# Counting edges per node window: one unit of 128 edges per step, in a ring of eight

## What was changed

A step is one unit, so that a window takes only the units that its edges touch: 781 + 160 = 941 instead of 1260. The one-hot tiles lie in a ring of eight slots; VectorE's slot is a constant, TensorE's is worked out in a register for each unit and addresses both operands. TensorE loads the bound of one window at a time. The closing product of zeros goes; ScalarE loads the bound of the window too and waits until that many units have been used. In the setup the tables of unit ids and edges have one unit for a row in place of three.

```diff
+HR = 8
+RT = E // P + NW
@@ setup, GpSimd
             for c in range(RC):
-                for q in range(EU):
-                    for k, ids in enumerate((src_rows, dst_rows)):
-                        pool.indirect_dma_start(er[:, k, c, q * P:(q + 1) * P], None, ids.rearrange("r (h e) -> (r h) e", e=P),
-                                                bass.IndirectOffsetOnAxis(ap=unit_i[:, c, q:q + 1], axis=0)).then_inc(er_in, 16)
+                for k, ids in enumerate((src_rows, dst_rows)):
+                    pool.indirect_dma_start(er[:, k, c, :], None, ids.rearrange("r (h e) -> (r h) e", e=P),
+                                            bass.IndirectOffsetOnAxis(ap=unit_i[:, c:c + 1], axis=0)).then_inc(er_in, 16)
@@ first_unit in place of window_iters
+        def first_unit(eng, w):
+
+            return eng.value_load(win_iter[0:1, bass.ds(w, 1)], min_val=0, max_val=RT)
@@ TensorE
-                iters = window_iters(mybir.EngineType.PE, v)
+                first = first_unit(pe, WG * v)
                 for b in range(WG):
                     w = WG * v + b
+                    past = first_unit(pe, w + 1)
                     ge(pe, win_ev, w - 3)
                     ge(pe, left_past, w - 3)
                     pe.nop(nofuse=True)
-                    pe.matmul(bank[b % 4][:, 0:CW], zero_b[:, 0:P], zero_b[:, :], start=True, stop=False)
-                    with pe.Fori(iters[b], iters[b + 1]) as r:
-                        for q in range(EU):
-                            pe.wait_ge(hot_ready, EU * r + q + 1)
-                            pe.matmul(bank[b % 4][:, 0:CW], hot_lo[:, q, :], hot_key[:, q, :], start=False, stop=False).then_inc(hot_used, 1)
-                    pe.matmul(bank[b % 4][:, 0:CW], zero_b[:, 0:P], zero_b[:, :], start=False, stop=True).then_inc(win_ps, 1)
+                    pe.matmul(bank[b % 4][:, 0:CW], zero_b[:, 0:P], zero_b[:, :], start=True, stop=True)
+                    with pe.Fori(first + 1, past + 1) as r:
+                        at = bass.ds(r & (HR - 1), 1)
+                        pe.wait_ge(hot_ready, r)
+                        pe.nop(nofuse=True)
+                        pe.matmul(bank[b % 4][:, 0:CW], hot_lo[:, at, :].rearrange("p a c -> p (a c)"),
+                                  hot_key[:, at, :].rearrange("p a c -> p (a c)"), start=False, stop=True,
+                                  skip_group_check=True).then_inc(hot_used, 1)
+                    first = past
@@ ScalarE
-                    act.wait_ge(win_ps, w + 1)
+                    past = act.value_load(win_iter[0:1, bass.ds(w + 1, 1)], min_val=1, max_val=RT)
+                    act.wait_ge(hot_used, past)
@@ VectorE
-            for r in range(RT):
-                for q in range(EU):
-                    ge(dve, hot_used, EU * (r - 1) + q + 1)
-                    dve.tensor_scalar(hot_lo[:, q, :], iota_lo[:, :], lo_s[:, q, r:r + 1], None, ALU.is_equal)
-                    dve.tensor_scalar(hot_key[:, q, :], iota_key[:, :], key_s[:, q, r:r + 1], None,
-                                      ALU.is_equal).then_inc(hot_ready, 1)
+            for r in range(1, RT + 1):
+                ge(dve, hot_used, r - HR)
+                dve.tensor_scalar(hot_lo[:, r % HR, :], iota_lo[:, :], lo_s[:, r - 1:r], None, ALU.is_equal)
+                dve.tensor_scalar(hot_key[:, r % HR, :], iota_key[:, :], key_s[:, r - 1:r], None,
+                                  ALU.is_equal).then_inc(hot_ready, 1)
```

More of the change, by code:

```diff
@@ L46 @@
 CW = WIN * NT
-EU = 3
-UNITS = -(-E // (EU * P))
-RT = E // (EU * P) + NW
+HR = 8
+RT = E // P + NW
 RC = -(-RT // P)
@@ L118, in program @@
         win_iter = sb("win_iter", [1, NW + 1], I32)
-        key_r = sb("key_r", [P, EU, RT], FP16)
-        lo_r = sb("lo_r", [P, EU, RT], BF16)
+        key_r = sb("key_r", [P, RT], FP16)
+        lo_r = sb("lo_r", [P, RT], BF16)
         src_ring = sb("src_ring", [P, 2, HCH, G], I32)
@@ L181, in program @@
         unit_f = sb("unit_f", [P, RC], F32, tables)
-        unit_q = sb("unit_q", [P, RC, EU], F32, tables)
-        unit_i = sb("unit_i", [P, RC, EU], I32, tables)
-        er = sb("er", [P, 2, RC, EU * P], I32, tables)
+        unit_i = sb("unit_i", [P, RC], I32, tables)
+        er = sb("er", [P, 2, RC, P], I32, tables)
         compare = ExitStack()
@@ L187, in program @@
         compare.close()
-        eh = sb("eh", [P, RC, EU * P], I32, tables)
+        eh = sb("eh", [P, RC, P], I32, tables)
         tables.close()
@@ L240, in program @@
         wins = ExitStack()
[L241 to L244, removed]
+        hot_lo = sb("hot_lo", [P, HR, P], BF16, wins)
+        hot_key = sb("hot_key", [P, HR, CW], BF16, wins)
+        key_s = sb("key_s", [P, RT], F32, wins)
+        lo_s = sb("lo_s", [P, RT], F32, wins)
         iota_key = sb("iota_key", [P, CW], FP16, wins)
@@ L271, in program @@
             sub_done, wexp_done, wmul_done, own_done, node_ps, node_add, ln_var, ln_sd, x1_ready, hot_ready,
-            hot_used, win_ps, win_ev, gin_in, xs_ready, conv_ps, conv_ev, xt_ps, xt_ev, hid_ps, hid_ev, map2,
+            hot_used, win_ev, gin_in, xs_ready, conv_ps, conv_ev, xt_ps, xt_ev, hid_ps, hid_ev, map2,
             lsm_e, lsm_s, lsm_l, y_ready, out_done, zero_ready, x_zero, iters_bcast, units_ready, src_out, left_made, acc_zero,
@@ L284, in program @@
             "sub_done wexp_done wmul_done own_done node_ps node_add ln_var ln_sd x1_ready hot_ready hot_used "
-            "win_ps win_ev gin_in xs_ready conv_ps conv_ev xt_ps xt_ev hid_ps hid_ev map2 lsm_e lsm_s lsm_l "
+            "win_ev gin_in xs_ready conv_ps conv_ev xt_ps xt_ev hid_ps hid_ev map2 lsm_e lsm_s lsm_l "
             "y_ready out_done zero_ready x_zero iters_bcast units_ready src_out left_made acc_zero tile_hot_ready step_owners left_ready "
@@ L333, in dense_windows @@
             return eng.value_load(counts[0:1, 2:3], min_val=0, max_val=NW - 1) + 1
-        def window_iters(engine, v):
-            return nc.values_load_multi_w_load_instructions(win_iter[0:1, bass.ds(WG * v, WG + 1)], [engine], min_val=0,
-                                                            max_val=RT)[1]
+        def first_unit(eng, w):
+            return eng.value_load(win_iter[0:1, bass.ds(w, 1)], min_val=0, max_val=RT)
         block = ctx.enter_context(nc.Block())
@@ L549, in _ @@
             link(pool.memset(minus_1[:, :], -1.0))
-            link(pool.iota(unit_q[:, :, :], [[0, RC], [1, EU]], base=EU, channel_multiplier=0, allow_small_or_imprecise_dtypes=True))
             pool.sem_inc(fill_ready, 3)
@@ L656, in _ @@
             for k in range(2):
-                for q in range(EU):
[L658 to L661, removed]
+                for c in range(RC):
+                    n = min(P, RT - c * P)
+                    mm = pe.transpose(bank[((3, 4), (0, 1))[k][c // 4]][:, c % 4 * P:c % 4 * P + n],
+                                      er[0:n, k, c, :].bitcast(F32), identf[0:n, 0:n])
             mm.then_inc(er_turned, 1)
@@ L1117, in _ @@
             link(dve.tensor_copy(wstart, r_a[0:1, 0:NP + 1:WIN]))
-            link(dve.tensor_scalar(win_iter[:, :], wstart, 1.0 / (EU * P), None, ALU.mult))
+            link(dve.tensor_scalar(win_iter[:, :], wstart, 1.0 / P, None, ALU.mult))
             link(dve.tensor_copy(wq, win_iter[:, :]))
-            link(dve.scalar_tensor_tensor(out=wt, in0=wq, scalar=float(EU * P), in1=wstart, op0=ALU.mult, op1=ALU.is_gt))
+            link(dve.scalar_tensor_tensor(out=wt, in0=wq, scalar=float(P), in1=wstart, op0=ALU.mult, op1=ALU.is_gt))
             link(dve.tensor_tensor(wq, wq, wt, ALU.subtract))
@@ L1147, in _ @@
             link(dve.tensor_tensor(unit_f[:, :], rid, iter_win[:, :], ALU.subtract))
-            link(dve.scalar_tensor_tensor(out=unit_q[:, :, :], in0=unit_f[:, :].unsqueeze(2).to_broadcast([P, RC, EU]),
-                                          scalar=float(EU), in1=unit_q[:, :, :], op0=ALU.mult, op1=ALU.add))
-            dve.tensor_scalar(unit_i[:, :, :], unit_q[:, :, :], float(2 * SROWS), None, ALU.min).then_inc(units_ready, 1)
+            dve.tensor_scalar(unit_i[:, :], unit_f[:, :], 1.0, float(2 * SROWS), ALU.add, ALU.min).then_inc(units_ready, 1)
             link(dve.tensor_scalar(iter_win[:, :], iter_win[:, :], float(CW), -float(CW), ALU.mult, ALU.add))
@@ L1187, in _ @@
             dve.tensor_scalar(gs[:, 3, :], gs[:, 3, :], carry_b[:, 3:4], None, ALU.max).then_inc(owner_ready, 1)
-            dve.wait_ge(er_in, 16 * RC * EU * 2)
+            dve.wait_ge(er_in, 16 * RC * 2)
             lows, keys = (er[:, k, :, :].bitcast(F32) for k in range(2))
@@ L1193, in _ @@
             link(dve.tensor_tensor(keys, keys, eh[:, :, :], ALU.add))
-            link(dve.tensor_tensor(keys, keys, iter_win[:, :].unsqueeze(2).to_broadcast([P, RC, EU * P]), ALU.subtract))
+            link(dve.tensor_tensor(keys, keys, iter_win[:, :].unsqueeze(2).to_broadcast([P, RC, P]), ALU.subtract))
```

(11 more changed lines are left out.)

## The program it belongs to

```python
agg = jax.ops.segment_sum(x[src], dst, num_segments=n_nodes)   # once in each of the two convolutions
h = (1.0 + eps) * x + agg
h = jax.nn.relu(h @ wa + ba) @ wb + bb
```

## Where the time went without the edit

| what | value |
| --- | --- |
| median of 3 runs | 3039.78 us |
| span of the profiled execution | 3034.3 us |
| TensorE busy | 1998.5 us (66%) |
| VectorE busy | 2397.0 us (79%) |
| ScalarE busy | 757.7 us (25%) |
| GpSimd busy | 1190.3 us (39%) |

### One profiled run, no edit

How to read it: one execution, slowest core, us unless ns; L and a number is a source line. 1 busy time by engine, 2 the same in 40 slices (tenths; PEclk the granted TensorE clock), 3 DMA queues, 4 the chain that set the end, 5 groups by cost and what they waited for, 6 DMA issues and landing times.

```text
span 3034.3 us, 33003 instructions
## 1 busy us (share of the span) xinstructions
PE 1998.5 (66%) x6500; PEld 797.8 (26%) x6501; DVE 2397.0 (79%) x4773; ACT 757.7 (25%) x1167; POOL 1190.3 (39%) x1017
## 2 busy tenths in 40 slices
PE   0000578888888878886668820466629888787797
PEld 0000233333333333332223310122202222222243
DVE  3531799999999999996669969988889998787800
ACT  2211233333333333332223300233300111121212
POOL 4827677777777777765545400000000000000000
PEclk9999999999999999997889965799969999899878
DMA  3334233333333333321211110466500000000000
GB/s 126 136 111 151 46 64 62 63 72 63 63 62 63 70 59 67 63 61 42 48 44 61 58 68 0 132 184 187 182 24 4 1 1 0 0 0 0 0 1 3
DMA packets 198157, 185.25 MB, mean 61 GB/s; under 512 B 142595, under 2 KB 155730, under 8 KB 196939
## 3 DMA queue, kind: packets, MB, share of 16 engines
q1 hardware_dynamic: 156454, 110.06, 13.4%
q0 software_dynamic: 36816, 41.66, 7.4%
q10 hardware_dynamic: 4832, 33.00, 2.7%
HBM read 107.19 MB, written 78.14 MB: 61 GB/s over the span
## 4 chain that ended last, share of the span: by engine, by line
POOL 26%; PE 23%; issue 20%; DVE 13%; DMA 12%; SPq 4%; DVEq 1%; ACT 1%; POOLq 0%; ACTq 0%
POOL h_stage L532 21%; PE quad L789 12%; DMA md<-group_sums 4%; PE quad L827 3%; DMA edge_rows<-h_stage 3%; SPq L370 3%; POOL blk_f L578 2%; DMA h_stage<-in_x,src_ring 2%; DVE mt L1312 2%; PE bank L757 2%; DVE hot_key L1410 2%; DVE em L1240 2%; PE bank L690 1%; PE quad L785 1%; DVE hot_lo L1409 1%
## 5 line engine op out<-in xcount | busy, mean ns | idle before, releaser
L532 POOL DMA_INDIRECT h_stage<-in_x,src_ring x784 | 900.7, 1149 | 260.7 <-issue 234.7
L690 PE MATMUL bank<-em,identf 128*128 128x512 f32 x1776 | 914.5, 619 | 90.1 <-ACT spb L933 88.1
L1240 DVE TENSOR_TENSOR em<-quad,blk_f 128x1024 f32<-128x1024 f32 x444 | 525.2, 1212 | 142.9 <-PE quad L680 96.1
L789 PE MATMUL quad<-hot_key,hot_lo 128*128 128x500 bf16 x1260 | 459.8, 399 | 31.2 <-DVE hot_key L1410 1.3
L1410 DVE TENSOR_SCALAR hot_key<-iota_key,key_s 128x500 bf16<-128x500 f16 x1260 | 428.8, 340 | 0.0
L690 PEld LDWEIGHTS bank<-em,identf 128*128 128x128 f32 x1776 | 320.3, 195 | 348.5 <-issue 248.3
L1409 DVE TENSOR_SCALAR hot_lo<-iota_lo,lo_s 128x128 bf16<-128x128 f16 x1260 | 307.3, 244 | 74.8 <-PE quad L789 74.1
L680 PE MATMUL quad<-wst,eft 100*128 100x512 bf16 x888 | 267.7, 406 | 35.2 <-DVE em L1240 35.1
L922 ACT ACTIVATE em<-em 128x1024 f32<-128x1024 f32 x222 | 231.3, 1055 | 151.4 <-DVE em L1285 144.6
L1248 DVE TENSOR_TENSOR em<-em 128x1024 f32<-128x1024 f32 x222 | 269.0, 1212 | 0.0
L1285 DVE TENSOR_TENSOR em<-em,spb 128x1024 f32<-128x1024 f32 x222 | 260.5, 1211 | 0.0
(11 more groups left out here) (265 smaller groups left out, 1806.1 us busy)
## 6 DMA issues: line engine op xcount, KB each, us to landing
md<-group_sums SPq DMA_DIRECT2D x136, 384.0 KB, 3.0
group_sums<-spb SPq DMA_DIRECT2D x111, 384.0 KB
edge_rows<-rows_f ACTq DMA_DIRECT2D x8, 3222.7 KB
h_stage<-in_x,src_ring POOLq DMA_INDIRECT x784, 2.5
ef_in<-in_edge_attr ACTq DMA_DIRECT2D x8, 781.2 KB
edge_rows<-h_stage SPq DMA_DIRECT2D x97, 64.0 KB, 4.1
fence<-fence_d SPq DMA_DIRECT2D x1, 3840.2 KB, 11.2
blk_f<-edge_rows,est_i POOLq DMA_INDIRECT x97, 3.5
```

The lines of the kernel that those rows point to most:

```text
L532: pool.indirect_dma_start(h_stage[:, k, j, :], None, x, bass.IndirectOffsetOnAxis(ap=src_ring[:, c % 2, n % HCH, j:j + 1], axis=0)).then_i ...
L690: mm = pe.matmul(bank[5][:, :], identf[:, :], em[:, b, j, :, :, :].rearrange("p i a o -> p (i a o)"), start=(j == 0), stop=(j == G - 1))
L789: pe.matmul(bank[b % 4][:, 0:CW], hot_lo[:, q, :], hot_key[:, q, :], start=False, stop=False).then_inc(hot_used, 1)
L1240: dve.tensor_tensor(em[:, b, 2 * q:2 * q + 2, :, :, :].rearrange("p j i a o -> p j i (a o)"), quad[:, 2 * q % 4:2 * q % 4 + 2, :].rearrang ...
```

## Expected

It took VectorE's pace as the bound: 941 x 0.42 = 395 us plus about 65 us of window starts, 460 against 601, 141 us less; with about 10 us from the setup, 2890 us, between 2835 and 3030 us.

## Timing with the edit

Run time went up by 10.9%.

The kernel after takes 3373.65 us (median of 4 runs, 3367.14 to 3376.3) against 3041.18 us for the kernel before beside it: ratio 1.1089, 95% interval 1.1073 to 1.1104. It is slower by 332 us. The profiled execution has a span of 3374.5 us against 3034.3 us.

A forecast was written before the change was run, and what follows sets the result against it.

The forecast's parts named there:

- they fit into the 0.33 us that TensorE waits now, or nearly: Counting stage, TensorE: the added branch, slot, two register addresses and no-op per unit fit in its 0.33 us wait.
- no row prices these: Counting stage, TensorE: no profile row gives the cost of the instructions added to each unit; no size given.
- VectorE's pace of 0.42 us and the 319 units removed: Counting stage, VectorE: a pair starts every 0.42 us, so removing 319 units saves 134 us.
- The ring of eight to run 3.4 us ahead: Counting stage: eight slots let VectorE run 3.4 us ahead, hiding part of the bound loads, except late.
- Window starts, 160 bounds at 0.4 us, 65 us exposed: Counting stage, TensorE: 160 bounds, one a window, at 0.4 us each, partly hidden, about 65 us exposed.
- The setup's 10 us: Setup: 8 of 24 indirect gathers go, starting 1.3 us apart, saving about 10 us.
- The way to the other side: Counting stage: TensorE control as bound, 0.6 us a unit, stage 677 us, kernel 3106 us; chance of slower 0.17.

## Afterwards

### Why the prediction was wrong

**The main cause.** TensorE's queue needs 0.82 us of instructions for each unit when every unit is a pass of a loop and is addressed by register, and VectorE makes a unit in 0.42 us. So the bound moved from VectorE to TensorE's queue, and 319 fewer units at twice the price are more: 941 x 0.82 = 772 us against 1260 x 0.42 = 529 us. The stage grew from 601.5 to 936.5 us. With each product cut from 500 to 128 columns the kernel still took 3362 us and units stayed 0.81 us apart, so the time of a product, from its columns or from the clock, isn't what sets the pace. With the register addresses taken out the distance fell to 0.57 us (3125 us), and with the wait joined to the product as well to 0.46 us (3021 us). That splits the 0.81 us: 0.24 for the slot and the addresses, 0.11 for a wait that stands by itself, 0.46 for the pass of the loop with its product. The kernel before with only its addresses put into registers shows the same from the other side: 3298.05 us against 3059.01 us with only its wait put by itself.

The trace accounts for the whole pass. From the start of one step in the queue to the start of the next, medians over the passes, it takes 88 ns to copy the counter, 106 for the wait, 97 for the slot, 124 for the addresses, 28 to send the weight load, 100 to count and 266 to branch back: 809 ns. These steps are longer than the instructions' own times because the queue shows nothing for 50 to 61 ns behind each instruction. The same sum is 568 ns without slot and addresses, and 461 ns with the wait joined as well, the 0.57 and 0.46 us that were measured.

**The step that failed: "they fit into the 0.33 us that TensorE waits now, or nearly".** This is the prediction's remark on what the change adds to each unit on TensorE: a branch, a slot, two register addresses and a no-op. With them a pass takes 0.82 us of TensorE's queue, and VectorE has a unit ready every 0.42 us. It was written beside "no row prices these", and that was wrong in part: the trace of the kernel before had the prices of the branch and of the counter, though not of a product addressed by register. The view of one line's instructions lists what the queue itself carries out; for the loop and for the loading of bounds in the kernel before:

```profile
L786 PEldq FUSED_REGOPS  x420: 44/44/50, 2268.3 to 2869.8; - x140
L786 PEldq ALU_OP  x420: 32/32/32, 2268.7 to 2870.5; - x140
L786 PEldq COMPARE_BRANCH  x420: 76/215/226, 2268.8 to 2870.6; - x140
...
L337 PEldq FUSED_REGOPS  x170: 146/146/158, 2263.4 to 2836.2; - x170
...
L337 PEldq TENSOR_LOAD <-win_iter x10: 1357/1362/1379, 2261.9 to 2830.1; - x10
```

A branch back at 215 ns was paid once for three units, inside their 1.27 us; at once a unit, with 44 ns to prepare the pass and 32 ns to count, it is 290 ns out of 420 before a wait, a slot, an address or a product is sent. And busy times of queue instructions understate: in the kernel after the six that go with a unit add up to 440 ns of 809. The rest is 341 ns of gaps behind them and 28 ns for the weight load. The gap stood in the trace of the kernel before too: 58 ns between its branch and the next instruction.

**VectorE's pace of 0.42 us and the 319 units removed: right, and worth nothing.** While slots were free VectorE started pairs 0.42 us apart as before (2272.64, 2273.06, 2273.49 us), and its busy time fell by 172 us. It became idle time, 446 us in place of 75.

**The ring of eight to run 3.4 us ahead: no use.** A ring covers the consumer's pauses, not a consumer that is slower on average. VectorE waited for a slot before 929 of its 941 pairs.

**Window starts, 160 bounds at 0.4 us, 65 us exposed: mis-sized.** They measured 165 us, 1.03 us each. A bound that is loaded by itself costs more than its share of a load of 17. In the kernel after:

```profile
L335 PEldq FUSED_REGOPS  x314: 51/151/156, 2272.5 to 3209.6; - x157
L335 PEldq TENSOR_LOAD <-win_iter x170: 295/302/315, 2272.2 to 3209.2; - x170
```

The load takes 0.30 us, the register work on it 0.15 and 0.05 us, and a check 0.02 us; with the gaps behind them the queue spends 0.76 us on one bound. The 17 bounds of the kernel before were cheap to fetch (1.36 us together), and most of their long stop was register work and the check on each, 0.28 us a bound with the gaps, 4.8 us of 6.97. Besides, hiding part of it needed a TensorE with time to spare, and the product of zeros and the start of the loop come on top.

**The setup's 10 us: seen, but small against the scatter.** The gathers of one table start over 19 us in place of 29 us. The first window then began at 2258 to 2274 us in the four profiles with the new setup (the kernel after and three variants of it) and at 2265 to 2272 us in the three with the old one, 5 us earlier on average. In the kernel after itself it began 5 us later than in the kernel before, so whether the gain reaches the stage isn't shown.

**The way to the other side had the right mechanism at too low a price.** This was the prediction's own account of how the change could lose: TensorE's control as the bound (it gave slower a chance of 0.17). It put that control at 0.6 us a unit and 0.7 us a window, 677 us; measured were 0.82 and 1.03 us, 937 us. The forecast of 2890 us held a stage of 460 us; the 477 us that it was short of make 3367 us, and the 7 us left to 3374 us are about the setup's gain that it had counted.

### What to carry to other kernels

Before a loop is cut into smaller passes, price one pass on the queue that runs it: read the queue's own rows (branch, counter, wait, addresses) for the loop as it is, add the gap behind each (50 to 61 ns here), and compare the whole pass with the pace of the engine that feeds it. Idle time that one engine shows while waiting for another isn't free room for control, because the queue's own instructions already run in it. Fixed addresses, the wait carried by the instruction itself and several units to a pass kept this queue at VectorE's pace of 0.42 us; a scheme that saves work on one engine by adding a branch for each unit on another has to win back both.

### What the runs showed of the hardware

In the loop of the kernel after TensorE's queue shows nothing for 50 to 61 ns (medians) between the end of one of its own instructions and the start of the next, or of the weight load. In the loop of the kernel before it was 58 ns behind a branch back and 50 ns ahead of a weight load. An instruction that takes 36 ns by its row so holds the queue for 97.

A compare-and-branch on TensorE's queue has two prices: 208 ns in the median, when it goes back, and 76 ns where a loop ends (the one at the end of a window at 3002.6 us). The Trainium skill, "Advanced Engine Details and Errata", section Control Flow Timing, gives about 108 ns for it; the trace disagrees on both sides, and the measurement decides.

Queue instructions didn't change with the array's clock: with fixed addresses and the wait by itself the stage ran at a granted clock of 0.51, with fixed addresses and the wait carried by the product at 0.87 and then 0.71, and the branch took 201 ns in the median of both. The Trainium skill, "TensorE: Matmul & The Clock Gate", section "Wait — 56ns, not 53.3ns?", says that the sequencer runs at its own 1.2 GHz whatever the array does; these rows agree that it doesn't follow the array, and no row shows its figure.

The granted clock was lower in the slower loops: 0.91 to 0.97 with a product each 0.42 us, 0.71 to 0.87 with one each 0.46 us, 0.50 to 0.51 (1.2 GHz) with one each 0.57 or 0.82 us. But it didn't go by the mean distance alone: the kernel before with register addresses, 0.62 us a unit on average, was granted 0.61 in 2280 to 2400 us and 0.86 in 2800 to 2850 us. At 1.2 GHz the products were 0.60 us long and still didn't set the time.
